# Layer-1 attention values issued in groups of four units instead of two

## The chip, the cores and the metric

The kernel runs as one program on all 8 NeuronCores of one Trainium2 chip. Each core computes its own half of one of four images, with no traffic between cores. The metric is the device time of the slowest core, in microseconds (us); lower is better.

## The reference

Two pre-normalised attention blocks, each with a residual, on x of shape (4, 32, 32, 768), 12 heads of 64 channels:

```python
# layer 0: full attention over 1024 tokens, with relative position biases
x = x + L0(_gn(x), Wq, bq, Wk, bk, Wv, bv, Wp, bp, rel_h, rel_w)
# layer 1: each token attends to a 7 x 7 neighbourhood (clipped at the border)
x = x + L1(_gn(x), qkv_w, out_w)

def L1(x, qkv_w, out_w):
    qkv = einsum('nsd,fd->nsf', x, qkv_w)
    q, k, v = split into 12 heads of 64
    scores = einsum('bnse,bnske->bnsk', q, k[neighbours]) / sqrt(64)
    attn = softmax(scores)
    o = einsum('bnsk,bnske->bnse', attn, v[neighbours])
    return einsum('nsd,fd->nsf', o, out_w)
```

## The kernel before

Every engine has its program written out by hand, and semaphores order them. The change touches one stage alone, layer 1's attention, on the 512 query tokens (16 rows) that a core owns and 608 keys.

The stage goes over 6 pairs of heads (p = 0 to 5), and in each pair over 5 units (u = 0 to 4), 30 units in all; n = 5p + u is a unit's number. A unit is one tile of up to 128 keys against the queries that can see it. Its two heads lie side by side. The widths of u = 0 to 4 are 352, 320, 224, 224 and 96 queries.

- TensorE, `scores(1, p, u)`, L1524: eight products with 64 rows each (two heads, four parts: three of the split q and k, one of the bias), into one of the two slots of `score` in PSUM, which alternate. Before it starts, it waits for `prob_ok` of unit n - 2 (L1541), whose exponential empties the slot.
- ScalarE, `exponential`, L898: reads the slot and writes `prob`, a ring of P_SLOTS = 6 slots. It waits for the scores of n, and for the values and the additions of n - 6.
- TensorE, `values(1, p, u)`, L1582: prob times v, fp32, 64 columns per head, into a bank of `lot` which belongs to the pair; a pair's first values wait for the output copy of pair p - 2 (L1578).
- VectorE, `begin_sums(p)`, L1184: copies the first-seen queries of units 0, 1 and 2 into `acc`; GpSimd, L782, adds the rest, one addition for each of units 1 to 4.
- TensorE, `shift(1, p + 1)`, L1492, after the scores of u = 2: turns the row maxima of the next pair; VectorE's `shift`, L1138, queued behind the three copies of `begin_sums(p)`, subtracts them from the mask.
- TensorE, `sums(1, p - 1, 0)`, L1596, after u = 3: the softmax denominators of the pair before. It waits for GpSimd's additions and, in `banks_free()`, for VectorE's `shift`.
- ScalarE, `out_copy(1, p, 0)`, L847: copies a pair's output out of PSUM once its last values are done; `sums_copy`, L854, the denominators; `out_hi`, L865, the high part of the normalised output.

TensorE's order in the stage is the loop at the end of its program: `scores` of unit n, and after every odd n > 1 the values of units n - 3 and n - 2; after the loop the values of 28 and 29. In layer 0 the same engine takes values in groups of GROUPED = 4. After the stage TensorE computes the output projection (L1374 to L1376), with `sums` of the last pair inside it.

Of the kernel before, what the change touches and what calls it, by code (L numbers as in the profile page):

```python
# [38 lines left out]
PAIRS = HEADS // 2  # L39
# [22 lines left out]
UNITS = (2 * QT, KEY_T)  # L62
ADDS = (2 * QT - 2, KEY_T - 1)
PARTS = (2, 1)
GROUPED = 4
# [17 lines left out]
def centre(i):  # L83

    return min(max(i, RADIUS), SIDE - 1 - RADIUS)


def query_span(key_tile):

    rows = range(4 * key_tile, 4 * key_tile + 4)  # L90
    near = [i for i in range(SIDE) if any(abs(centre(i) - r) <= RADIUS for r in rows)]
    return near[0] * SIDE, min((near[-1] + 1) * SIDE, OWN)
# [8 lines left out]
def unit_at(layer, u):  # L101

    if layer == 0:
        return u % QT, u // QT * HALF, (u // QT + 1) * HALF
    t = ORDER[1][u]
    return t, *query_span(t)


def keys_of(f, t):

    end = min((t + 1) * 128, SPAN[f])
    return slice(t * 128, end), end - t * 128


def seen_and_new(u):

    _, a, b = unit_at(1, u)
    seen = max([0] + [unit_at(1, e)[2] for e in range(u)])
    return (a, min(b, seen)), (max(a, seen), b)
# [60 lines left out]
def units_before(f, p):  # L180
    return f * PAIRS * UNITS[0] + p * UNITS[f]


def unit_no(f, p, u):
    return units_before(f, p) + u + 1
# [29 lines left out]
def part_no(f, p, h):  # L215
    return f * PAIRS * PARTS[0] + p * PARTS[f] + h + 1


def last_part(f, p):
    return part_no(f, p, PARTS[f] - 1)  # L220
# [12 lines left out]
def columns_of(f, h):  # L233

    return slice(h * HALF, (h + 1) * HALF)
# [43 lines left out]
def rows_of(h):  # L279
    return slice(64 * h, 64 * h + 64)  # L280
# [18 lines left out]
def build(nc, x_in, w_in, bqk_in, bv_in, bp_in, rel_in, onehot_src, block_in, mask_in, group_src, ident_in,  # L299
# [236 lines left out]
    def o_raw_at(f, p, cols):  # L536

        return (kept1 if f else kept)[:, 2 * p, cols]
# [24 lines left out]
    with nc.Block() as block:  # L563
# [169 lines left out]
        def _(gp):  # L733
# [17 lines left out]
            for f in range(LAYERS):  # L751
                for p in range(PAIRS):
                    for u in range(UNITS[f]):
                        ug = units_before(f, p) + u
                        t, a, b = unit_at(f, u)
                        now = prob[:, ug % P_SLOTS, :, 0:b - a]
                        before = adds_before(f, p)
# [33 lines left out]
        def _(act):  # L791
            def weight_hi(f, c):

                s = slot_of(f, c)
                act.wait_ge(raw_in[s], 16 * len(loads_until(f, c)))
                nc.scalar.activation(w_hi[s][:, :, :], raw[s][:, :, :], ACT.Copy).then_inc(w_hi_ok, 1)  # L796
# [41 lines left out]
            def out_copy(f, p, h):  # L838


                if f == 0:
                    act.wait_ge(pv_done, unit_no(f, p, (h + 1) * QT - 1))
                    act.wait_ge(score_ok, unit_no(f, p, 11 + 4 * h))
                else:
                    act.wait_ge(pv_done, unit_no(f, p, UNITS[1] - 1))
                src = lot[:, 2 + p % 2 if f else 3, :]
                nc.scalar.activation(o_raw_at(f, p, columns_of(f, h)), src, ACT.Copy).then_inc(out_copied, 1)  # L847

            def sums_copy(f, p, h):

                act.wait_ge(sum_mm, part_no(f, p, h))
                if part_no(f, p, h) > 2:
                    act.wait_ge(recip_ok, part_no(f, p, h) - 2)
                nc.scalar.activation(sums4[:, turn(f, p, h), :], lot[:, sums_bank(f, p, h), 0:CHUNK],  # L854
                                     ACT.Copy).then_inc(sums_out, 1)

            def out_hi(f, p, h):

                act.wait_ge(scaled, part_no(f, p, h))
                cols = columns_of(f, h)  # L860
                dst, src = o_halves(f, p, cols)[0], o_raw_at(f, p, cols)
                if f == 0:
                    nc.scalar.activation(dst, src, ACT.Identity, bias=bv[:, p:p + 1]).then_inc(o_hi_ok, 1)
                else:
                    nc.scalar.activation(dst, src, ACT.Copy).then_inc(o_hi_ok, 1)  # L865
# [23 lines left out]
            def exponential(f, p, u):  # L889

                ug = units_before(f, p) + u
                t, a, b = unit_at(f, u)
                keys = keys_of(f, t)[1]
                act.wait_ge(score_ok, ug + 1)
                if ug >= P_SLOTS:
                    act.wait_ge(pv_done, ug + 1 - P_SLOTS)
                    act.wait_ge(added, add_no(*EVERY_UNIT[ug - P_SLOTS]))
                nc.scalar.activation(prob_at(ug, keys, b - a), score[0:keys, slot_at_unit(f, ug), :, 0:b - a],  # L898
                                     ACT.Exp, scale=SCALE).then_inc(prob_ok, 1)
# [7 lines left out]
            for j in range(TILES):  # L907
# [8 lines left out]
                if 2 <= j < PAIRS + 2:  # L916
                    p = j - 2
# [88 lines left out]
            for p in range(PAIRS):  # L1006
                for u in range(UNITS[1]):
                    exponential(1, p, u)
                    if u == 2 and p:
                        out_copy(1, p - 1, 0)  # L1010
                    if u == 4 and p:
                        sums_copy(1, p - 1, 0)
                        if p >= LATE:
                            out_hi(1, p - LATE, 0)
                    if (p, u) == (1, 0):
                        weight_hi(1, CHUNKS - 1)
# [354 lines left out]
        def _(pe):  # L1371
# [114 lines left out]
            def shift(f, p):  # L1486

                pe.wait_ge(wide_ok, pair_no(f, p))
                maxima_read()
                banks_free()  # L1490
                for t in range(OWN_QT if f else QT):
                    last = nc.tensor.matmul(mx_all[:, t * 128:(t + 1) * 128],  # L1492
                                            wide_at(f, p)[:, t // 2, t % 2 * 128:t % 2 * 128 + 128],
                                            ident[:, :], start=True, stop=True)
                last.then_inc(shift_mm, 1)
                shifts_issued[0] += 1
# [67 lines left out]
            def values(f, p, u):  # L1564

                t, a, b = unit_at(f, u)
                keys = keys_of(f, t)[1]
                ug = units_before(f, p) + u
                pe.wait_ge(prob_ok, ug + 1)
                if f == 0:  # L1570
                    bank, first, final = 3, t == 0, t == QT - 1
                    before = part_no(f, p, u // QT) - 1
                    if first and before:
                        pe.wait_ge(out_copied, before)
                else:
                    bank, first, final = 2 + p % 2, u == 0, u == UNITS[1] - 1
                    if first:
                        pe.wait_ge(out_copied, part_no(f, p - 2, 0) if p > 1 else last_part(0, LAST))  # L1578
                        pe.wait_ge(max_ok, maxima_issued[0])
                at = 0 if f == 0 else a  # L1580
                for h in range(2):
                    last = nc.tensor.matmul(  # L1582
                        lot[rows_of(h), bank, at:at + b - a],
                        (v1 if f else v)[0:keys, t, p * 128 + 64 * h:p * 128 + 64 * h + 64],
                        prob[0:keys, ug % P_SLOTS, h, 0:b - a],
                        start=first, stop=final, skip_group_check=(f == 1))
                last.then_inc(pv_done, 1)

            def sums(f, p, h):

                pe.wait_ge(added, adds_before(f, p) + ((QT - 1) * (h + 1) if f == 0 else ADDS[1]))
                banks_free()
                maxima_read()
                for n in range(4):
                    a = n % 2 * CHUNK
                    last = nc.tensor.matmul(lot[32 * n:32 * n + 32, sums_bank(f, p, h), 0:CHUNK], ones[:, :],  # L1596
                                            acc_at(f, p)[:, n // 2, a:a + CHUNK], start=True, stop=True)
                last.then_inc(sum_mm, 1)
                sums_issued[0] += 1
# [204 lines left out]
            every = [(p, u) for p in range(PAIRS) for u in range(UNITS[1])]  # L1804
            for n, (p, u) in enumerate(every):
                scores(1, p, u)
                if n % 2 and n > 1:
                    values(1, *every[n - 3])
                    values(1, *every[n - 2])
                if u == 2 and p < LAST:  # L1810
                    shift(1, p + 1)
                if u == 3 and p:
                    sums(1, p - 1, 0)
# [104 lines left out]
```

## Time and profile before

| What | us |
|---|---|
| median of 3 runs | 681.18 (680.71 to 742.99) |
| the profiled execution, its time | 681.59 |
| its span, core 4 (the slowest) | 679.8 |
| spans of cores 0 to 7 | 678.2, 675.9, 678.3, 673.6, 679.8, 674.0, 678.8, 676.3 |
| granted clock of cores 0 to 7, mean | 0.990, 0.990, 0.987, 0.992, 0.987, 0.992, 0.987, 0.992 |
| TensorE busy on core 4 | 655.5 (96%) |
| ScalarE, VectorE, GpSimd busy | 275.9 (41%), 373.3 (55%), 243.6 (36%) |

The span runs from the first to the last instruction of a core; the execution's time is 1.8 us longer. One of the three runs, 742.99, stands far above the other two; the median is not touched by it. Times in the rows below are microseconds from the start of the span of the core named.

### The profile page before, as it was taken

The numbers are of one execution on the slowest core, as the hardware profiler recorded it, in microseconds if no ns is written. First come the engines' busy times: TensorE is split into PE (matmuls) and PEld (weight loads), VectorE is DVE, ScalarE is ACT, GpSimd is POOL, SyncE is SP. The second block draws the span as 40 slices with busy tenths as digits, with TensorE's granted clock in tenths as the row PEclk, the third lists the DMA queues.
The fourth block names the chain that finished last, engine by engine and source line by source line (L and its number), as shares of the span: only waits on it lengthen the run. The fifth ranks groups of instructions, "written<-read, shape, count | busy, mean of one in ns | idle before, by whom it ended". The sixth has DMA issues, their size and how long they took to land.

```text
span 679.8 us, 10396 instructions; the slowest of 8 cores (673.6 to 679.8 us)
## 1 busy us (share of the span) xinstructions
PE 655.5 (96%) x4186; PEld 477.0 (70%) x4186; DVE 373.3 (55%) x467; ACT 275.9 (41%) x323; POOL 243.6 (36%) x117
## 2 busy tenths in 40 slices
PE   7899899999999999999999999898999999999998
PEld 2587677888997556556555565456888988996676
DVE  4754334245416677767776674372566455515753
ACT  0433334421255737657476455550024221235530
POOL 0200000000007768787888778991011000004620
PEclk9899999999999999999999999998999999998999
DMA  8211544111015225143351235524051121120112
GB/s 247 82 48 63 139 171 170 47 48 47 9 24 88 38 57 91 35 77 56 69 86 25 51 53 151 113 92 143 1 202 47 47 83 59 47 80 23 40 47 94
DMA packets 48335, 52.46 MB, mean 77 GB/s; under 512 B 31264, under 2 KB 36384, under 8 KB 48288
## 3 DMA queue, kind: packets, MB, share of 16 engines
q1 hardware_dynamic: 47904, 51.53, 29.0%
q8 instruction: 34, 0.56, 0.4%
q10 hardware_dynamic: 384, 0.26, 0.1%
q14 instruction: 13, 0.11, 0.0%
HBM read 29.75 MB, written 7.86 MB: 55 GB/s over the span
## 4 chain that ended last, share of the span: by engine, by line
PE 82%; POOL 6%; DVE 4%; DMA 3%; ACT 3%; issue 1%; SPq 0%; POOLq 0%; ACTq 0%
PE score L1524 14%; PE score L1374 13%; PE lot L1582 13%; PE score L1375 12%; PE score L1376 12%; PE lot L1447 9%; POOL acc L770 6%; DMA xin<-x_t 2%; PE lot L1596 2%; PE lot L1492 1%; DMA raw<-weights 1%; PE lot L1374 1%; PE lot L1375 1%; PE lot L1376 1%; PE lot L1411 1%
## 5 line engine op out<-in xcount | busy, mean ns | idle before, releaser
L770 POOL TENSOR_TENSOR acc<-acc,prob 128x1024 f32<-128x1024 f32 x72 | 181.3, 2518 | 11.7 <-ACT prob L898 1.9
L898 ACT ACTIVATE prob<-score 128x1024 f32<-128x1024 f32 (+4 forms) x126 | 114.5, 917 | 86.3 <-PE score L1524 85.4
L1112 DVE TENSOR_REDUCE max_part<-lot 128x1 f32<-128x512 f32 x160 | 102.5, 682 | 50.5 <-PE lot L1447 48.9
L1524 PE MATMUL score<-q_hi,k_both 64*128 64x512 f32 (+4 forms) x504 | 108.4, 386 | 2.5 <-ACT prob L898 2.5
L770 POOL TENSOR_TENSOR acc<-prob 128x1024 f32<-128x1024 f32 x12 | 29.0, 2416 | 215.6 <-ACT prob L898 183.5
L1582 PE MATMUL lot<-prob,v 128*64 128x512 f32 (+4 forms) x504 | 104.5, 552 | 0.0
L1524 PEld LDWEIGHTS score<-q_hi,k_both 64*128 64x128 f32 (+1 forms) x504 | 64.5, 185 | 24.3 <-ACT prob L898 9.8
L1447 PE MATMUL lot<-k_both,q_hi 64*128 64x512 f32 (+2 forms) x240 | 76.2, 403 | 2.6 <-DVE max_part L1112 1.8
L1026 DVE TENSOR_TENSOR w_lo<-raw,w_hi 128x1536 fp32r<-128x1536 f32 x22 | 42.0, 1908 | 61.9 <-ACT w_hi L796 61.9
L1524 PE MATMUL score<-q_lo,k_both 64*128 64x512 f32 (+4 forms) x252 | 71.5, 365 | 0.0
L1582 PEld LDWEIGHTS lot<-prob,v 128*64 128x64 f32 (+1 forms) x504 | 32.6, 138 | 52.8 <-issue 46.7
L1447 PE MATMUL lot<-onehot,b_hi 64*128 64x512 f32 x192 | 65.0, 391 | 0.0
L782 POOL TENSOR_TENSOR acc<-acc,prob 128x384 f32<-128x384 f32 (+2 forms) x24 | 23.9, 997 | 114.6 <-DVE acc L1184 109.9
L1374 PE MATMUL score<-in_b,w_hi 128*128 128x512 f32 x136 | 54.0, 397 | 0.1
L796 ACT ACTIVATE w_hi<-raw 128x1536 fp32r<-128x1536 f32 x24 | 35.5, 1480 | 45.7 <-DMA raw<-weights 45.7
L1447 PEld LDWEIGHTS lot<-k_both,q_hi 64*128 64x128 f32 x240 | 37.0, 184 | 23.1 <-issue 12.3
L1375 PE MATMUL score<-in_a,w_hi 128*128 128x512 f32 x136 | 53.0, 390 | 0.0
L1376 PE MATMUL score<-in_b,w_lo 128*128 128x512 f32 x136 | 52.9, 389 | 0.0
L1154 DVE RECIPROCAL recip<-sums 128x256 f32<-128x256 f32 x18 | 31.5, 1748 | 31.4 <-ACT sums L854 31.4
L886 ACT ACTIVATE v<-score 128x256 f32<-128x256 f32 (+1 forms) x39 | 15.0, 384 | 70.4 <-PE score L1376 70.3
L1374 PE MATMUL score<-w_hi,in_b 128*128 128x256 f32 x144 | 41.6, 289 | 0.0
L1375 PE MATMUL score<-w_lo,in_b 128*128 128x256 f32 x144 | 40.7, 283 | 0.0
(132 smaller groups left out, 1347.1 us busy)
## 6 DMA issues: line engine op xcount, KB each, us to landing
raw<-weights SPq DMA_DIRECT2D x24, 768.0 KB, 4.8
g_mem<-g SPq DMA_DIRECT2D x6, 1024.0 KB, 4.6
kept<-recip SPq DMA_DIRECT2D x136, 32.0 KB, 1.9
packed<-b_hi SPq DMA_DIRECT2D x60, 64.0 KB, 2.4
packed<-b_lo SPq DMA_DIRECT2D x60, 64.0 KB, 2.4
xin<-x_t SPq DMA_DIRECT2D x6, 512.0 KB, 9.3
xr<-x_t SPq DMA_DIRECT2D x6, 512.0 KB, 5.4
b_lo_raw<-g_mem SPq DMA_DIRECT2D x12, 128.0 KB, 3.1
```

The source lines that it names most:

```text
L770: nc.gpsimd.tensor_tensor(acc[:, :, :], with_, now, ALU.add).then_inc(added, 1)
L796: nc.scalar.activation(w_hi[s][:, :, :], raw[s][:, :, :], ACT.Copy).then_inc(w_hi_ok, 1)
L898: nc.scalar.activation(prob_at(ug, keys, b - a), score[0:keys, slot_at_unit(f, ug), :, 0:b - a], ACT.Exp, scale=SCALE).then_inc(prob_ok, 1)
L1026: nc.vector.tensor_tensor(w_lo[s][:, :, :], raw[s][:, :, :], w_hi[s][:, :, :].bitcast(F32), ALU.subtract).then_inc(w_lo_ok, 1)
L1112: nc.vector.reduce_max(max_part[:, t, part, h:h + 1], lot[:, (2 * n + h) % 3, :], AX.X)\
L1154: nc.vector.reciprocal(recip4[:, n, :], sums4[:, n, :]).then_inc(recip_ok, 1)
L1374: nc.tensor.matmul(out, w[0], a[0], start=first, stop=False)
L1375: nc.tensor.matmul(out, w[0], a[1], start=False, stop=False)
L1376: return nc.tensor.matmul(out, w[1], a[0], start=False, stop=last)
L1447: return nc.tensor.matmul(lot[:, bank, 0:b - a], w, x, start=(e == 0), stop=(e == 1))
L1524: return nc.tensor.matmul(out_of(h), w, x, start=(k == 0), stop=(k == parts - 1))
L1582: last = nc.tensor.matmul(lot[rows_of(h), bank, at:at + b - a], (v1 if f else v)[0:keys, t, p * 128 + 64 * h:p * 128 + 64 * h + 64], prob[ ...
```

## The change

TensorE: after the scores of unit n = 5, 9, 13, ..., 29 (n % 4 == 1) it takes the values of the four units n - 5 to n - 2. The values of 28 and 29 still follow the loop, right behind the group of n = 29. Groups thus stand at 7 places instead of 14; every product is the same as before.

ScalarE: the output copy of pair q stood behind the exponential of u = 2 of pair q + 1 (n = 7, 12, 17, 22, 27). It now stands behind the exponential of `copied_after(q)`, the unit whose scores the group with the pair's last values follows: n = 9, 13, 17, 21, 29.

```diff
+def copied_after(p):
+
+    done = (p + 1) * UNITS[1] - 1
+    return next(n for n in range(done + 2, PAIRS * UNITS[1]) if n % GROUPED == 1)
 ...
                 for u in range(UNITS[1]):
                     exponential(1, p, u)
-                    if u == 2 and p:
-                        out_copy(1, p - 1, 0)
+                    for q in range(PAIRS - 1):
+                        if p * UNITS[1] + u == copied_after(q):
+                            out_copy(1, q, 0)
 ...
             for n, (p, u) in enumerate(every):
                 scores(1, p, u)
-                if n % 2 and n > 1:
-                    values(1, *every[n - 3])
-                    values(1, *every[n - 2])
+                if n % GROUPED == 1 and n > 1:
+                    for e in range(n - GROUPED - 1, n - 1):
+                        values(1, *every[e])
```

## Rows read from the trace of the kernel before

**Rows 1.** The page, part 4: the chain that ended last, shares of the span by engine.

```profile
PE 82%; POOL 6%; DVE 4%; DMA 3%; ACT 3%; issue 1%; SPq 0%; POOLq 0%; ACTq 0%
```

**Rows 2.** Stretches of core 4: busy time, granted clock (PEclk), DMA share, GB/s.

```profile
608.60:650.90 42.30, 40.86 (x423) 27.11 (x421) 27.45 (x39) 24.74 (x46) 22.16 (x23) 0.96 0.14 42
613.00:616.50 3.50, 3.50 (x24) 1.73 (x24) 1.54 (x4) 0.54 (x1) 2.93 (x3) 0.54 0.00 0
```

**Rows 3.** The same stretch on core 2.

```profile
613.00:616.50 3.50, 3.50 (x40) 2.21 (x38) 1.70 (x5) 1.40 (x3) 2.78 (x3) 1.00 0.00 0
```

**Rows 4.** Timeline, TensorE: start, duration of the first, line, operation, [idle before].

```profile
611.38 0.48 PE L1524 MATMUL score<-q_hi,k_both 64*128 64x224 f32 x4 [1.06 <-ACT prob L898]
...
613.24 2.50 PE L1582 MATMUL lot<-prob,v 128*64 128x352 f32 x8
...
618.23 0.56 PE L1524 MATMUL score<-q_hi,k_both 64*128 64x320 f32 x4
...
618.91 0.39 PE L1524 MATMUL score<-q_hi,k_both 64*128 64x224 f32 x4
...
619.45 0.98 PE L1582 MATMUL lot<-prob,v 96*64 96x96 f32 x8
620.36 0.66 PE L1492 MATMUL lot<-ident,wide 128*128 128x128 f32 x4
620.95 0.48 PE L1524 MATMUL score<-q_hi,k_both 64*128 64x224 f32 x4
...
621.85 0.64 PE L1596 MATMUL lot<-acc,ones 128*32 128x256 f32 x8 [0.19 <-issue]
622.41 0.37 PE L1524 MATMUL score<-q_hi,k_both 64*96 64x96 f32 x4
...
622.88 1.14 PE L1582 MATMUL lot<-prob,v 128*64 128x320 f32 x8
623.95 0.59 PE L1524 MATMUL score<-q_hi,k_both 64*128 64x352 f32 x4
...
624.70 0.46 PE L1524 MATMUL score<-q_hi,k_both 64*128 64x320 f32 x4
...
625.38 0.77 PE L1582 MATMUL lot<-prob,v 128*64 128x224 f32 x8
...
630.16 0.55 PE L1524 MATMUL score<-q_hi,k_both 64*128 64x352 f32 x4
...
630.97 0.98 PE L1582 MATMUL lot<-prob,v 128*64 128x224 f32 x8
...
639.72 0.48 PE L1524 MATMUL score<-q_hi,k_both 64*128 64x224 f32 x4
...
650.94 0.50 PE L1374 MATMUL score<-q_hi,w_hi 128*128 128x512 f32 x1
```

**Rows 5.** Groups on ScalarE, 608 to 651 us, shapes apart.

```profile
L898 ACT ACTIVATE prob<-score 128x448 f32<-128x448 f32 x12 | 6.5, 543 | 4.3 <-PE score L1524 4.3
L898 ACT ACTIVATE prob<-score 128x704 f32<-128x704 f32 x6 | 4.5, 751 | 1.9 <-PE score L1524 1.8
L898 ACT ACTIVATE prob<-score 128x640 f32<-128x640 f32 x6 | 4.2, 699 | 1.6 <-PE score L1524 1.6
```

**Rows 6.** Timeline, ScalarE.

```profile
610.58 1.33 ACT L898 ACTIVATE prob<-score 128x704 f32<-128x704 f32 x2
...
621.70 0.54 ACT L898 ACTIVATE prob<-score 128x448 f32<-128x448 f32 x1 [0.63 <-PE score L1524]
```

**Rows 7.** Timeline, VectorE.

```profile
641.04 1.01 DVE L1184 COPY acc<-prob 128x64 f32<-128x64 f32 x1 [0.19 <-ACT prob L898]
641.98 0.67 DVE L1138 TENSOR_TENSOR b_hi<-b_lo,lot 128x512 fp32r<-128x512 f32 x1
```

**Rows 8.** Timeline, GpSimd: the last sums of the stage.

```profile
649.41 3.41 POOL L782 TENSOR_TENSOR acc<-acc,prob 128x384 f32<-128x384 f32 x3 [0.17 <-POOL acc L782]
```

**Rows 9.** Timeline, TensorE: the last product of the sums.

```profile
653.90 0.64 PE L1596 MATMUL lot<-acc,ones 128*32 128x256 f32 x8
```

## The prediction

> **What bounds the kernel now.** I read the chain that ended last first: TensorE holds 82% of the span, no other engine more than 6% [rows 1]. Then the stage that the change touches. It lasts some 42 us of the 679.8, until the output projection starts at 650.94 [rows 4], and TensorE is busy in 40.9 of the 42.3 us around it, ScalarE in 24.7, VectorE in 27.5, GpSimd in 22.2 [rows 2]. So the stage ends when TensorE's list of work ends, and behind it stands the output projection, again TensorE's. What counts is how long TensorE takes for the same products in the new order: the filling and draining at each change of kind of product, and every wait for ScalarE or VectorE. Third, TensorE's own timeline, where both can be seen [rows 4]. All numbers are core 4's, the slowest.
>
> **Lengths of the pieces**, start to start. Scores of 320 queries behind values take 0.68 (618.23 to 618.91), the same behind other scores and ahead of values also 0.68 (624.70 to 625.38), and 0.54 is one of 224 (618.91 to 619.45), again with one change of kind [rows 4]. So a 320 unit is 0.58, and each end at which the kind changes adds 0.10; a 224 unit is 0.45. A 96 unit with both ends took 0.47 (622.41 to 622.88), so 0.28 without. One of 352 took 0.75 with its front end (623.95 to 624.70) and 0.81 with its far end behind a 96 unit (630.16 to 630.97): 0.65 or, there, 0.71 [rows 4]. A group of values of 448 columns (96 + 352) takes 0.91 (619.45 to 620.36), one of 544 columns 1.07 (622.88 to 623.95): 1.67 ns a column and 0.16 to fill [rows 4].
>
> **The change, part by part.**
>
> *Seven places for values fall away* (n = 3, 7, 11, 15, 19, 23, 27). The columns stay, so each gives back its fill of 0.16 and, where scores then follow scores directly, 0.10 at either end: 0.36. That holds at five. At n = 7 a shift and at n = 23 the sums follow, so that the scores are left in any case: 0.16. Sum 5 x 0.36 + 2 x 0.16 = 2.1 us gained. Only this term is sure.
>
> *Scores now run four in a row, with two slots.* Scores of n wait for the exponential of n - 2. The round trip: an exponential starts 0.75 after the start of a 224 unit of 0.55 (620.95 to 621.70), thus 0.20 behind the unit's end [rows 4, 6]; it takes 0.75, 0.70 or 0.54 for widths 352, 320, 224 [rows 5]; the scores that wait start 0.05 behind it (610.58 + 0.75 to 611.38) [rows 4, 6]. Today values stand in between and cover that, except at n = 2, where TensorE idles 1.06 us. Now I go through the runs:
> - n = 5 waits for 3: 0.55 + 0.20 + 0.54 + 0.05 = 1.34 behind the start of unit 3, TensorE has 0.55 + 0.28 of work: 0.5 idle.
> - n = 12 waits for 10: 0.74 + 0.20 + 0.75 + 0.05 = 1.74, work of units 10 and 11 is 1.32: 0.4 idle.
> - n = 17 waits for 15: 0.71 + 0.20 + 0.75 + 0.05 = 1.71, work 0.71 + 0.58: 0.4 idle.
> - n = 28 waits for 26: 0.68 + 0.20 + 0.70 + 0.05 = 1.63, work 0.68 + 0.45 (pair 5 has no shift to cover it): 0.5 idle.
> - At n = 8, 9, 13, 23, 24 a shift (0.59) or the sums stand in between, and at 16 and 21 the unit two before is the short one: nothing.
>
> Sum 1.8 us, and 0.1 to fill again behind each, 0.4.
>
> *The sums wait for VectorE's shift.* From the scores of u = 2 the chain is exponential, VectorE's last copy of the three, its shift, and then the sums. In pair 4 it took 2.93 us (639.72 to the end of the row at 641.98), and that copy of 64 elements took 1.01 in it [rows 4, 7]; had it taken a third of that, the chain would be 2.3. TensorE has 0.65 + 0.59 + 0.65 = 1.9 of its own between. Today values stand inside (pairs 2 and 4) or ahead of the shift (1 and 3), and the wait is at most 0.27 (621.85 less 620.95 less 0.63) [rows 4]. In the new order nothing stands inside for pairs 1 and 4, and nothing right ahead of the shift either: a wait of 0.5 to 1.1 in each, 0.3 of which pair 1 has already. Pairs 2 and 3 stay as they are. Sum 0.8 to 1.9; I take 1.3, between the ends, because whether the copy meets GpSimd's first addition is a matter of a tenth of a microsecond.
>
> *The output copies.* Each goes behind the exponential of its own group, and while ScalarE waits there TensorE is at values; the next exponential has no scores to read yet. At n = 21 the pair's last values are the fourth of the group, and the copy (0.6) holds up the exponential of 22 by at most 0.2, which the shift covers. The first values of a pair need the copy of two pairs before, one group or more earlier. Cost 0; uncovered it would be 0.6 once or twice. The ring of six prob slots: the exponential of n needs the values of n - 6, and the group at n - 1 or earlier holds them. No wait.
>
> *The end.* The group at n = 29 and the values of 28 and 29 are one block of 1312 columns, 2.35 us, ahead of the output projection. The last additions end at 652.82, and the sums that need them start at 653.90, so there is 1.1 us to spare [rows 8, 9]; TensorE's part from unit 26 on gets no more than 0.4 shorter, so the spare stays. No transfer is moved.
>
> **Sum.** -2.1 + 1.8 + 0.4 + 1.3 = +1.4 us. On core 4 the clock takes something off: from 613.0 to 616.5 it was granted 0.54 (1.2 GHz for most of it) [rows 2], behind the idle 1.06 us at 611.38, and the group of 672 columns at 613.24 has a busy time of 2.50, where the rate above gives 1.28 [rows 4]. Core 2 kept 1.00 in the same stretch [rows 3]. A wait that falls into that stretch (n = 5) loses nothing to the slow clock: 0.2 to 0.3 off. That gives +1.2 us: the profiled execution would go from 681.59 to 682.8, its span from 679.8 to 681.0, and the median of 681.18 to 682.4. The terms' own bounds give +0.7 to +2.1, or 681.9 to 683.3. All of this is far inside 2% (13.6 us), about what a measurement of this kernel can tell from no change.
>
> **Rivals.**
>
> *The two slots don't bind (faster).* If the exponential ends 0.4 to 0.5 us earlier against TensorE than I work out, the waits at n = 5, 12, 17, 28 vanish, and the 2.1 of gain is left with only the sums against it: -2.1 to -0.8, 679.1 to 680.4. It decides at n = 12: a round trip under 1.3 us instead of 1.74. For it: the modelled ends of matmuls. Against it: the start of every exponential here follows its scores by the same 0.2, and the one place where scores run in a row today, n = 2, does wait. Chance 0.13.
>
> *The clock falls again (slower).* The new idle spots of 0.4 to 1.1 us are of the size of the one that preceded the fall on core 4. The stretch of 3.5 us at 0.54 lost 3.5 x 0.46 = 1.6 us [rows 2]. One or two more falls on the core that decides: 684.0 to 685.6. All six new spots (four rounds of the slots, two sums) would make 6 x 1.6 = 9.8 us, 692.2. For it: the fall at the start. Against it: core 2 had the same idle spot and no fall [rows 3], and the new spots are shorter and far apart. Chance 0.15, of which 0.02 is for all six. The Trainium skill ("TensorE: Matmul & The Clock Gate", A second HAM failure mode: psum-queue depth-cycling) tells of a kernel in which short idle spots between groups of matmuls, at the change of PSUM banks, made the clock swing between its two levels; by that rule the time is that of the six falls, and this trace agrees with it at n = 2 alone.
>
> *It does nothing that shows.* Gains and waits cancel within 0.5 us: 680.7 to 681.7, chance 0.12.
>
> My forecast has the remaining 0.60. The range 679.2 to 685.0 takes in nearly all of these cases. Beyond 2% on either side I know only an unforeseen block: faster 0.01, same 0.96, slower 0.03.
>
> **What would show it.** In the profile after: seven groups of values, each with a fill of 0.16; TensorE idle 0.4 to 0.5 ahead of the scores of n = 5, 12, 17 and 28, released by ScalarE; sums of pairs 1 and 4 0.5 us or more behind the scores ahead of them; the stage from unit 0 to the first output product about 1.4 us longer on cores whose clock stays at 1.00. It is wrong if scores in a row show no idle time, if a copy on ScalarE holds up exponentials, or if the granted clock falls at a new place.

## The result and the profile after

The changed kernel takes 682.25 us (median of 15 runs, 681.42 to 694.72) against 681.18 (15 runs): the ratio is 1.0019, with a 95% interval of 1.0011 to 1.0028, or +1.3 us (0.7 to 1.9). Forecast were 682.4 and +1.2. The ratios leave out runs in which the cores of a die ran at a lower granted clock; a kernel below without a ratio had at most two other runs, and the first comparison of five_late had none, so that its figure says nothing of the kernel.

The one profiled execution took 681.65 us and its slowest core 679.9, against 681.59 and 679.8 before; 682.8 and 681.0 were forecast, so for this execution the forecast missed. A single execution is too coarse for 1.3 us: in the profile after, the stage begins anywhere from 602.5 to 608.1 us on the eight cores, in the one before from 603.1 to 609.0.

The useful measure is finer: the stage, from the first product of the scores of unit 0 to the first product of the output projection. It repeats to a few hundredths of a microsecond on all cores whose granted clock stays at 1.00 in it.

| Stage, us | clock at 1.00 | cores with a fall of the clock |
|---|---|---|
| before | 40.51 to 40.53 (cores 0, 2, 3, 7) | 42.10 to 42.12 (1, 4, 5, 6) |
| after | 41.85 to 41.86 (1, 3, 4, 5) | 43.36 to 43.45 (0, 2, 7), 44.75 (6) |

So the stage got 1.34 us longer where the clock stays up, and 1.25 to 1.34 where it falls once (43.36 to 43.45 against 42.11); that is the change of the kernel's time, within its interval. The place to look is a core without a fall. These are TensorE's rows on core 1 of the changed kernel, the spots that the prediction named; L1531 are scores, L1589 values, L1499 the shift, L1603 the sums, L1381 the output projection, and the bracket is the idle time ahead and its releaser.

```profile
607.63 0.59 PE L1531 MATMUL score<-q_hi,k_both 64*128 64x352 f32 x4
...
611.96 0.29 PE L1531 MATMUL score<-q_hi,k_both 64*96 64x96 f32 x4
...
612.76 0.59 PE L1531 MATMUL score<-q_hi,k_both 64*128 64x352 f32 x4 [0.34 <-ACT prob L904]
...
617.45 0.48 PE L1531 MATMUL score<-q_hi,k_both 64*128 64x224 f32 x4
...
618.60 0.64 PE L1603 MATMUL lot<-acc,ones 128*32 128x256 f32 x8 [0.44 <-issue]
...
622.21 0.46 PE L1531 MATMUL score<-q_hi,k_both 64*128 64x320 f32 x4
...
623.23 0.48 PE L1531 MATMUL score<-q_hi,k_both 64*128 64x224 f32 x4 [0.26 <-ACT prob L904]
...
623.87 0.66 PE L1499 MATMUL lot<-ident,wide 128*128 128x128 f32 x4
...
628.58 0.45 PE L1531 MATMUL score<-q_hi,k_both 64*128 64x320 f32 x4
...
629.60 0.48 PE L1531 MATMUL score<-q_hi,k_both 64*128 64x224 f32 x4 [0.27 <-ACT prob L904]
...
630.23 1.74 PE L1589 MATMUL lot<-prob,v 128*64 128x224 f32 x16
...
632.49 0.48 PE L1531 MATMUL score<-q_hi,k_both 64*128 64x224 f32 x4
...
633.39 0.64 PE L1603 MATMUL lot<-acc,ones 128*32 128x256 f32 x8 [0.19 <-POOL acc L788]
...
638.56 0.48 PE L1531 MATMUL score<-q_hi,k_both 64*128 64x224 f32 x4
...
640.00 0.64 PE L1603 MATMUL lot<-acc,ones 128*32 128x256 f32 x8 [0.73 <-POOL acc L788]
...
644.48 0.38 PE L1531 MATMUL score<-q_hi,k_both 64*128 64x224 f32 x4
...
645.44 0.48 PE L1531 MATMUL score<-q_hi,k_both 64*128 64x224 f32 x4 [0.36 <-ACT prob L904]
...
646.08 0.64 PE L1603 MATMUL lot<-acc,ones 128*32 128x256 f32 x8
...
649.49 0.50 PE L1381 MATMUL score<-q_hi,w_hi 128*128 128x512 f32 x1
```

The second number of a timeline row runs from the start of the first of the merged instructions to the end of the last; it is not the duration of the first, as [rows 4] is headed. The lengths here are therefore read start to start, as the prediction did with [rows 4]. From 622.21 to 623.23 are 1.02 us for unit 11, which takes 0.59 when nothing holds up what follows: 0.43 of waiting ahead of unit 12, named as ScalarE's. The bracket says 0.26 only, because the modelled ends of the matmuls reach into the gap. In the same way 0.80 less 0.28 (from 611.96) gives 0.52 ahead of unit 5, 1.02 less 0.59 (from 628.58) 0.43 ahead of unit 17, 0.96 less 0.43 (from 644.48) 0.53 ahead of unit 28. The scores behind such a gap are longer too, by 0.10 (623.23 to 623.87 is 0.64, not 0.53) at units 12, 17 and 28, and by 0.04 at unit 5. What released unit 12 is on ScalarE: two exponentials from 622.42 on, of which the first, of unit 10, takes the 0.75 of its width [rows 5] and ends at 623.17, and the scores start 0.06 behind it.

```profile
622.42 1.35 ACT L904 ACTIVATE prob<-score 128x704 f32<-128x704 f32 x2 [1.48 <-PE score L1531]
```

The sums start at 618.60, 1.15 behind the scores of unit 8, where 0.63 is their length: 0.52 of waiting, where it was 0.26 in [rows 4]. In pair 4 it is 640.00 less 638.56 less 0.64: 0.80, where values stood before. The row calls GpSimd the releaser, but VectorE's shift ended at 639.90 (0.68 from 639.22), 0.10 ahead of the sums.

```profile
638.65 0.65 DVE L1191 COPY acc<-prob 128x64 f32<-128x64 f32 x1 [0.55 <-ACT prob L904]
639.22 0.68 DVE L1145 TENSOR_TENSOR b_hi<-b_lo,lot 128x512 fp32r<-128x512 f32 x1
```

The next lines give a stretch, the busy times of TensorE, its weight loads, VectorE, ScalarE and GpSimd, the granted clock, the DMA share and GB/s. First the whole stage on core 1, then a stretch at its start on core 6, the slowest of all (span 679.9):

```profile
607.60:649.50 41.90, 38.25 (x422) 26.80 (x421) 27.54 (x39) 25.18 (x46) 22.64 (x23) 1.00 0.15 44
```

```profile
611.00:617.00 6.00, 5.73 (x28) 3.08 (x28) 1.69 (x3) 2.62 (x4) 3.47 (x4) 0.50 0.00 0
```

Core 6 was granted 0.50 over six microseconds, where [rows 2] has 0.54 over three and a half. Its stage is 2.9 us longer than core 1's; a usual fall costs 1.5 to 1.6. Core 0 is one with a usual fall. Its unit 5 starts at 609.66, behind the wait for its slot, and the clock is still whole up to 609.58:

```profile
604.53:609.58 5.05, 3.74 (x45) 3.16 (x44) 3.15 (x6) 4.04 (x7) 0.61 (x1) 1.00 0.47 156
609.66:613.00 3.34, 3.34 (x16) 1.96 (x18) 1.35 (x2) 1.92 (x3) 2.88 (x4) 0.50 0.00 0
```

### The profile page after: what moved, and what is told of

Same layout as the page of the kernel before. It is cut to its first block, busy times and chain, and to the rows that moved or that the text cites. A ratio compares the mean times of both kernels' runs of the same rounds, so it can differ in the third digit from the quotient of the medians.

```text
span 679.9 us, 10396 instructions; the slowest of 8 cores (674.8 to 679.9 us)
## 1 busy us (share of the span) xinstructions
PE 655.0 (96%) x4186; PEld 478.5 (70%) x4186; DVE 371.7 (55%) x467; ACT 276.2 (41%) x323; POOL 242.9 (36%) x117
## 4 chain that ended last, share of the span: by engine, by line
PE 81%; POOL 6%; DVE 4%; ACT 3%; DMA 3%; issue 1%; SPq 0%; POOLq 0%; ACTq 0%
PE score L1531 14%; PE score L1381 13%; PE lot L1589 12%; PE score L1382 12%; PE score L1383 12%; PE lot L1454 9%; POOL acc L776 6%; DMA xin<-x_t 2%; PE lot L1603 2%; PE lot L1499 1%; PE lot L1381 1%; DMA raw<-weights 1%; PE lot L1382 1%; PE lot L1383 1%; PE lot L1418 1%
## 5 line engine op out<-in xcount | busy, mean ns | idle before, releaser
L1531 PE MATMUL score<-q_hi,k_both 64*128 64x512 f32 (+4 forms) x504 | 108.4, 387 | 3.6 <-ACT prob L904 3.6
L1589 PE MATMUL lot<-prob,v 128*64 128x512 f32 (+4 forms) x504 | 103.7, 554 | 0.0
L1531 PEld LDWEIGHTS score<-q_hi,k_both 64*128 64x128 f32 (+1 forms) x504 | 64.7, 185 | 23.8 <-ACT prob L904 10.0
L1531 PE MATMUL score<-q_lo,k_both 64*128 64x512 f32 (+4 forms) x252 | 71.6, 366 | 0.0
L1589 PEld LDWEIGHTS lot<-prob,v 128*64 128x64 f32 (+1 forms) x504 | 33.5, 139 | 53.9 <-issue 47.6
L1381 PE MATMUL score<-in_b,w_hi 128*128 128x512 f32 x136 | 53.7, 395 | 0.1
L1381 PE MATMUL score<-w_hi,in_b 128*128 128x256 f32 x144 | 41.6, 289 | 0.0
```

What stands on the lines that cost most here:

```text
L1381: nc.tensor.matmul(out, w[0], a[0], start=first, stop=False)
L1531: return nc.tensor.matmul(out_of(h), w, x, start=(k == 0), stop=(k == parts - 1))
L1589: last = nc.tensor.matmul(lot[rows_of(h), bank, at:at + b - a], (v1 if f else v)[0:keys, t, p * 128 + 64 * h:p * 128 + 64 * h + 64], prob[ ...
```

## The experiments

Stage lengths on cores with the clock at 1.00, and the ratio of the kernel's time to that of the kernel before:

| Kernel | stage, us | ratio (95%) | cores of 8 with a fall at the stage's start |
|---|---|---|---|
| before | 40.51 | | 4 |
| after | 41.86 | 1.0019 (1.0011 to 1.0028) | 4 |
| copies_only | 40.51 | 1.0011 (1.0000 to 1.0022) | 2 |
| short_after | 39.52 | 0.9987 (0.9976 to 0.9998) | 2 |
| short_before | 40.51 | 1.0005 (0.9994 to 1.0015) | 3 |
| sums_free_after | 40.27 | 0.9999 (0.9987 to 1.0010) | 2 |
| sums_free_before | 39.98 | | 1 |
| free_short_after | 38.43 | | 2 |
| groups_of_one | 43.47 | | 0 |
| late_before | 40.31 | 0.9994 (0.9977 to 1.0011) | 0 |
| five | 38.04 to 38.10 | 0.9961 (0.9943 to 0.9979) | 0 |
| five_late | 38.01 | 0.9948 (0.9931 to 0.9965) | 0 (16 cores) |

**The copies alone.**

```diff
-                    if u == 2 and p:
-                        out_copy(1, p - 1, 0)
+                    for q in range(PAIRS - 1):
+                        if p * UNITS[1] + u == copied_after(q):
+                            out_copy(1, q, 0)
```

> The kernel before with the output copies alone moved (behind the exponentials of units 9, 13, 17, 21, 29); groups of values stay at two. The measure is the stage from the scores of unit 0 to the first product of the output projection, on cores whose clock stays at 1.00: 40.51 us before, 41.86 with the whole change. My theory (waits of TensorE in the longer runs of scores): the copies cost nothing, 40.5 (40.4 to 40.7), total time as before. Rival (the moved copies hold up exponentials on ScalarE): a good part of the 1.35 us shows here, 41.2 or more.

Measured: 40.51 us, the same to a hundredth. The copies' new place costs nothing with groups of two. The kernel's own ratio, 1.0011, touches 1 at its lower end; the stage says that it isn't the stage.

**The waits for a slot of the scores**, taken away by shortening the four exponentials that set them, in the changed kernel and in the one before.

```diff
+SHORT = (3, 10, 15, 26)
 ...
+                if f and ug - units_before(1, 0) in SHORT:
+                    b = a + 32
                 nc.scalar.activation(prob_at(ug, keys, b - a), score[0:keys, slot_at_unit(f, ug), :, 0:b - a],
                                      ACT.Exp, scale=SCALE).then_inc(prob_ok, 1)
```

The cut leaves out that GpSimd clears two slots of `prob` ahead of the stage, for which the exponential of unit 3 waits.

> The whole change, but the exponentials of units 3, 10, 15 and 26 take only 32 of their queries per head, so that they end 0.35 to 0.55 us sooner (the softmax of those units is left incomplete; GpSimd clears two prob slots ahead of the stage). The wait of TensorE for the slot of the scores is what these four set. My theory: the waits of 0.43 to 0.52 us ahead of units 12, 17 and 28 vanish, with 0.1 each to fill again, and of the 0.52 ahead of unit 5 some 0.2 is left: the stage goes from 41.86 to 39.9 (39.7 to 40.2), below the 40.51 of before. Rival (the waits are not what costs, but the order of products on TensorE or the sums' wait for VectorE): 41.5 or more.

> The kernel before with the same four exponentials shortened (the softmax of those units is left incomplete). In it values stand between these units and the scores that need their slot. My theory: the stage stays at 40.5 (40.4 to 40.6). Rival (shorter exponentials help anywhere, by less work on ScalarE): it falls by 1 us or more, as in the changed kernel.

Measured: 39.52, below the expected range, and 40.51. With the four waits gone, but for a rest of 0.21 ahead of unit 5 and 0.05 ahead of unit 28, the same change makes the stage 1.0 us shorter instead of 1.3 longer; without groups of four the shortening does nothing. TensorE's rows on core 1 (unit 10 at 622.30, then 11, 12; 26 at 643.10, then 27, 28) have no bracket of idle time any more:

```profile
622.30 0.59 PE L1539 MATMUL score<-q_hi,k_both 64*128 64x352 f32 x4
...
623.05 0.45 PE L1539 MATMUL score<-q_hi,k_both 64*128 64x320 f32 x4
...
623.64 0.38 PE L1539 MATMUL score<-q_hi,k_both 64*128 64x224 f32 x4
...
624.17 0.66 PE L1507 MATMUL lot<-ident,wide 128*128 128x128 f32 x4
...
643.10 0.56 PE L1539 MATMUL score<-q_hi,k_both 64*128 64x320 f32 x4
...
643.79 0.38 PE L1539 MATMUL score<-q_hi,k_both 64*128 64x224 f32 x4
...
644.27 0.48 PE L1539 MATMUL score<-q_hi,k_both 64*128 64x224 f32 x4
...
644.90 0.64 PE L1611 MATMUL lot<-acc,ones 128*32 128x256 f32 x8
```

Unit 11 takes 0.59 and unit 12 0.53, where they took 1.02 and 0.64; unit 27 takes 0.48 where it took 0.96. The step was 2.34, more than the 1.96 expected: in pair 4 the sums also waited only 0.35 instead of 0.80. There VectorE's three copies (1.01 us from 637.61) were done about when GpSimd's first addition began (638.47); in the changed kernel the last copy ran beside it. That this is the cause was not tried by itself. So 0.45 of the 2.34 are not the slots' waits but this one. The last copy of VectorE and GpSimd's first addition in short_after:

```profile
638.42 0.20 DVE L1199 COPY acc<-prob 128x64 f32<-128x64 f32 x1
```

```profile
638.47 1.02 POOL L790 TENSOR_TENSOR acc<-acc,prob 128x384 f32<-128x384 f32 x1 [2.53 <-ACT prob L912]
```

In the changed kernel such an addition runs from 638.25 to 639.25, over most of the copy at 638.65:

```profile
638.25 1.00 POOL L788 TENSOR_TENSOR acc<-acc,prob 128x384 f32<-128x384 f32 x1 [2.26 <-DVE acc L1191]
```

**The sums' wait for VectorE.** Shift and sums use different banks of `lot`, so that the wait can go in layer 1.

```diff
-                banks_free()
+                if f == 0:
+                    banks_free()
+                elif sums_issued[0]:
+                    pe.wait_ge(sums_out, sums_issued[0])
```

> The whole change, but in layer 1 the products of the sums no longer wait for VectorE's shift (it reads another PSUM bank than the one that the sums write). My theory: the waits ahead of the sums of pairs 1, 3 and 4 (0.49, 0.25 and 0.80 us in the changed kernel's trace) vanish, and little comes back elsewhere: the stage goes from 41.86 to 40.3 (40.2 to 40.6). Rival (GpSimd's additions are what the sums wait for, as the trace names them at two of the three): 41.4 to 41.9, or 41.86 unchanged.

> The kernel before with the sums of layer 1 not waiting for VectorE's shift. My theory: two waits of 0.27 us go (pairs 1 and 3): the stage from 40.51 to 40.0 (39.9 to 40.1). With the same edit the changed kernel gave 40.27, so that 0.3 us of the change's loss would be left, by the slots' waits alone. Rival (another engine stands right behind the shift): 40.3 or more.

Measured: 40.27 (1.59 less; the three waits read off above are 0.52, 0.27 and 0.80, together 1.59) and 39.98 (0.53 less, two waits of 0.26). So the change had added 1.06 us to this wait. The sums now follow the scores of units 8 and 23 at once, on core 0:

```profile
616.18 0.48 PE L1531 MATMUL score<-q_hi,k_both 64*128 64x224 f32 x4
...
616.82 0.64 PE L1606 MATMUL lot<-acc,ones 128*32 128x256 f32 x8
...
636.51 0.48 PE L1531 MATMUL score<-q_hi,k_both 64*128 64x224 f32 x4
...
637.15 0.64 PE L1606 MATMUL lot<-acc,ones 128*32 128x256 f32 x8
```

0.64 from either row of scores to its sums. GpSimd was not what they waited for, whatever the rows of the changed kernel name.

**Both at once**, to see the gain of the seven places by itself.

> The changed kernel with both edits: the sums don't wait for VectorE's shift, and the exponentials of units 3, 10, 15 and 26 take 32 queries per head (their softmax left incomplete). What is left against the kernel before without that wait (39.98) is the gain of the seven places alone, 2.1 us by the prediction, less a rest of waiting ahead of unit 5. If the terms add: 41.86 - 1.59 - 1.89 = 38.4 us (38.2 to 38.6), a gain of 1.6 us. If the gain is the whole 2.1: 37.9. If other waits come up behind those removed: 39 or more.

Measured: 38.43. The terms add. Against 39.98, the kernel before without its waits for VectorE, that is a gain of 1.55 us. The trace still has a rest of waiting in it, 0.20 ahead of unit 5 and 0.05 ahead of unit 28, and 0.04 and 0.10 to fill behind them, so the places are worth 1.9 to 2.0.

**Groups of one**, the same term in the other direction.

```diff
-                if n % 2 and n > 1:
-                    values(1, *every[n - 3])
+                if n > 1:
                     values(1, *every[n - 2])
```

> The kernel before with the values of one unit at a time (behind the scores of unit n those of n - 2): 14 more places for values, same products. My theory of the gain (0.16 us to fill a group, 0.10 at each end where scores would follow scores): 8 x 0.36 + 6 x 0.16 = 3.8 us more, less 0.5 for the two waits of the sums that values now cover: the stage goes from 40.51 to 43.8 us (43.3 to 44.3). Rival (the change of kind costs TensorE little, and the 2.1 us of gain were never there): under 41.5.

Measured: 43.47 us, 2.96 more for fourteen places more and 0.5 less of the sums' wait: 3.5 us for 14 places, 0.25 each, where 3.8 were expected. The products are the same and the order alone is different, so that the price of a place is shown in both directions.

**A better order.** The wide units 0 and 1 are the ones whose exponentials are too long for the next but one scores. Values can cover exactly that spot: one group of five for each pair, behind unit 1.

```diff
-                if n % 2 and n > 1:
-                    values(1, *every[n - 3])
-                    values(1, *every[n - 2])
-                if u == 2 and p < LAST:
+                if u == 1 and p:
+                    for e in range(n - 6, n - 1):
+                        values(1, *every[e])
+                if u == 1 and p < LAST:
                     shift(1, p + 1)
                 if u == 3 and p:
                     sums(1, p - 1, 0)
-            values(1, *every[-2])
-            values(1, *every[-1])
+            for e in range(-5, 0):
+                values(1, *every[e])
```

With it the output copies stand at u = 1 and the sums don't wait for the shift.

> Groups of five, one for each pair, behind the scores of u = 1 (n = 6, 11, ..., 26), the last five after the loop; the shift stands right behind the group, the sums stay behind u = 3 and don't wait for VectorE's shift; output copies behind the exponential of u = 1. No scores then wait for a slot from unit 6 on: the wide units 0 and 1 are followed by values, the narrow ones by the sums. My theory: the fills and ends saved (eight places fewer than before) come without waits: stage 37.4 us (37.0 to 38.0), the kernel 3.1 us faster than before, 678.0 (ratio 0.9955). Rival (longer runs of scores always wait, whatever stands where): 40 or more. Rival (additions on GpSimd, now further behind, hold up prob slots or the sums): TensorE idle ahead of the sums, 38.5 to 40.

Measured: 38.04 to 38.10, and the kernel is 0.9961 of the one before (2.7 us faster). This is above the expected range of 37.0 to 38.0. Against 39.98, the kernel before without the sums' wait, the order is worth 1.9 us of the stage; the other 0.53 are that wait. In the rows of core 5, the pair from unit 10 on runs as worked out, but unit 2 still starts 2.55 us into the stage, as before (the exponential of unit 0 sets it; I had let it come earlier), and unit 25 takes 1.21 instead of 0.71 (636.58 to 637.79), since its bias part (637.52) waits for VectorE's shift, which ends at 637.47. Unit 15 takes 0.17 more than its 0.71.

```profile
608.38 0.66 PE L1492 MATMUL lot<-ident,wide 128*128 128x128 f32 x4
609.51 0.48 PE L1524 MATMUL score<-q_hi,k_both 64*128 64x224 f32 x4 [0.47 <-ACT prob L898]
...
617.78 0.55 PE L1524 MATMUL score<-q_hi,k_both 64*128 64x352 f32 x4
...
618.49 0.45 PE L1524 MATMUL score<-q_hi,k_both 64*128 64x320 f32 x4
...
619.16 2.27 PE L1582 MATMUL lot<-prob,v 128*64 128x352 f32 x20
621.37 0.66 PE L1492 MATMUL lot<-ident,wide 128*128 128x128 f32 x4
621.96 0.48 PE L1524 MATMUL score<-q_hi,k_both 64*128 64x224 f32 x4
...
622.50 0.38 PE L1524 MATMUL score<-q_hi,k_both 64*128 64x224 f32 x4
...
623.04 0.64 PE L1599 MATMUL lot<-acc,ones 128*32 128x256 f32 x8
...
636.58 0.55 PE L1524 MATMUL score<-q_hi,k_both 64*128 64x352 f32 x4
...
637.52 0.43 PE L1524 MATMUL score<-b_hi,onehot 64*128 64x352 f32 x2 [0.23 <-DVE b_hi L1138]
637.79 0.45 PE L1524 MATMUL score<-q_hi,k_both 64*128 64x320 f32 x4
```

**The idle spot at the stage's start.** In every trace so far but that of five, where the shift fills part of the spot and 0.47 are left, TensorE idles 1.06 us ahead of unit 2: a rounding of weights (1.48 us on ScalarE) stands ahead of the first exponential. Moved, with groups of five and with groups of two:

```diff
-O_WEIGHTS = {..., 2 * KEY_T + 1: QK_CHUNKS + 3, 3 * KEY_T - 1: QK_CHUNKS + 4}
+O_WEIGHTS = {..., 2 * KEY_T + 1: QK_CHUNKS + 3}
 ...
-                    if (p, u) == (1, 0):
-                        weight_hi(1, CHUNKS - 1)
+                    if (p, u) in ((0, 4), (2, 1)):
+                        weight_hi(1, CHUNKS - 2 + (p > 0))
 ...
-                if p == 1:
-                    weight_lo(1, CHUNKS - 1)
+                if p in (0, 2):
+                    weight_lo(1, CHUNKS - 2 + (p > 0))
```

> As five, and ScalarE's rounding of the weights of chunk 10, which stood ahead of the first exponential (1.48 us), moves behind the exponential of unit 4, that of chunk 11 behind unit 11, with VectorE's parts behind them. TensorE's idle spot of 1.06 us ahead of unit 2 should shrink to under 0.3. My theory: stage 37.1 (36.8 to 37.8), and no fall of the granted clock at the start of the stage on any core, where 2 to 5 of 8 cores had one so far, for 1.6 us and more: some 1 us more off the kernel's time, 676.8. Rival (the clock falls by what the stage itself does, not by that idle spot): falls on 2 or more cores as before. Rival (the weights then come late for the output projection): TensorE idle behind the stage.

> Groups of five with the weights moved, against the kernel before, once more, since the first comparison had no undisturbed runs of it. The profile had the stage at 38.01 us on all cores and no fall of the clock. Theory: 2.5 us by the stage and up to 1.6 for the falls that no longer hit the slowest core: 677.5 (ratio 0.9945, 0.993 to 0.996). Rival (the move of the weights costs behind the stage what it gives in it): as five alone, 0.996, or above it.

> The kernel before with one edit: the rounding of the weights of chunk 10, which stands ahead of the first exponential, moves behind the exponential of unit 4 (that of chunk 11 behind unit 11). Groups stay at two. TensorE's idle spot ahead of unit 2 shrinks from 1.06 to about 0.2 us: stage 39.7 (39.5 to 40.1) instead of 40.51. Theory (the clock falls at the start of the stage because of that idle spot): 0 cores of 8 with a fall. Rival (it is the small products of the stage's start, or the length of the runs of scores): 2 to 4 cores of 8 as in the kernels with groups of two so far.

Measured: stage 38.01 in both profiles of five_late, above the expected range of 36.8 to 37.8, and a ratio of 0.9948 in the second comparison (3.5 us faster, 2.4 to 4.7), the lowest of the study. (The first comparison is recorded as 1.0187, 1.0142 to 1.0231, with times of 692.75 to 694.28 us.) The stage itself gained under 0.1 over five, and the two ratios overlap, so that a gain of the move is not shown. The time was won at one spot and lost at others: on core 3 of the second profile unit 2 starts 2.01 us into the stage and unit 25 takes 0.71, but units 10 and 20 take 1.09 and 1.02 instead of 0.71, and unit 14 waits 0.33 for its slot.

```profile
616.02 0.55 PE L1524 MATMUL score<-q_hi,k_both 64*128 64x352 f32 x4
...
617.11 0.46 PE L1524 MATMUL score<-q_hi,k_both 64*128 64x320 f32 x4
```

With groups of two the stage is 40.31, outside the expected 39.5 to 40.1: unit 2 comes 0.8 sooner, as the row shows, but the roundings now stand between exponentials, and 0.2 ahead of unit 7, 0.1 behind it and 0.3 ahead of the sums of pair 3 come back. On core 3:

```profile
607.20 0.59 PE L1524 MATMUL score<-q_hi,k_both 64*128 64x352 f32 x4
...
608.96 0.48 PE L1524 MATMUL score<-q_hi,k_both 64*128 64x224 f32 x4 [0.26 <-ACT prob L898]
```

No core of these three profiles, nor of five, has a fall of the clock: 0 of 32. In the nine profiles whose idle spot is 1.06 us it is 20 of 72 cores, 0 to 4 of 8 in each. late_before differs from the kernel before in the move alone, and has 0 of 8 where the kernels with groups of two and the spot have 10 of 32. That points to the idle spot as part of what brings the fall, but eight cores don't prove it, and the spot doesn't always bring one: groups_of_one has it and 0 of 8.

## Why the prediction was right, and where it was not

*The stage is TensorE's.* Right: 1.34 us in the stage is the 1.3 us of the kernel.

*Gain of the seven places, 2.1 us.* From the changed kernel's own trace: waits of 1.91 us at four units, 0.34 to fill behind them, 1.06 more ahead of the sums, together 3.31, and the stage grew by 1.34: the gain was 1.97. free_short_after gives 1.9 to 2.0 as well. Slightly too large; where a wide unit follows one of 96 the saving is 0.29 and not 0.36.

*Waits for a slot, 1.8 us and 0.4.* Right in place and size: 0.5, 0.4, 0.4, 0.5 were forecast, 0.52, 0.43, 0.43, 0.53 are there, and short_after shows the cause. The 0.4 to fill behind them was 0.34.

*The sums' wait, 0.8 to 1.9, taken as 1.3.* It was 1.06, in the places named: 0.26 more in pair 1 and 0.80 in pair 4. VectorE's last copy met GpSimd only in part (0.65 in the row at 638.65, between the 1.01 of [rows 7] and a third of that). The term was 0.24 too large. Its lower end was also too high by the prediction's own rows: a chain of 2.3 less 1.9 leaves 0.4 for each pair, so 0.5 and not 0.8 in all.

*The output copies, 0.* Shown by copies_only for groups of two; in the changed kernel none of the waits read off is theirs.

*The clock takes 0.2 to 0.3 off on cores with a fall.* This step failed. The stage with a usual fall grew by 1.25 to 1.34, against 1.34 without a fall: under 0.1 off. A fall costs 1.5 to 1.6 there, as before. The step took the wait ahead of unit 5 to lie inside the slow stretch; in the changed kernel it is over when the fall begins on the three cores with a usual one (core 0: 1.00 up to 609.58, unit 5 at 609.66), and it is still 0.33 in the bracket.

*The sum.* By the stage it was +1.4 against 1.34, and the closeness is partly luck: the gain was 0.13 too large, the slots' waits 0.11 too small, the refilling 0.06 and the sums' wait 0.24 too large, and these errors cancel. The 0.2 taken off for the clock has no support, and the kernel's time, known to 0.7 to 1.9, can't tell +1.2 from +1.4. The bounds of +0.7 to +2.1 aren't what the terms give either: these are +0.9 to +2.0 ahead of the clock's part, with the lower end of the sums' wait taken as 0.8.

*The rivals.* "The two slots don't bind" is refuted by the four gaps. "It does nothing that shows" is refuted by the stage, and by the lower end of the kernel's interval, 0.7 us. "The clock falls again": in the two kernels with the change's order of products and all waits for slots (after, sums_free_after), 16 cores, no fall stands at a new place, and the number of cores with one (6 of 16) is within what kernels of the old order have (10 of 32 in before, copies_only, short_before, sums_free_before). But one fall lasted twice as long, on core 6, and made that core the slowest of the profiled execution: without the 1.3 us beyond a usual fall its span would be 678.6, below core 5's 678.8. Whether the change makes falls likelier stays open. Over the executions on record in which every core's mean clock is 0.98 or more, from several comparisons, a core's mean span grew from 676.4 (43 executions) to 678.0 us (14), by 1.6 with a standard error of 0.2, and its mean clock went from 0.9899 to 0.9892, with one of 0.0003. That is a hint of a few more falls, not a proof. (The price of all six falls in the prediction, 9.8 us, should be 6 x 1.6 = 9.6.) The Trainium skill ("TensorE: Matmul & The Clock Gate", A second HAM failure mode: psum-queue depth-cycling) would have had the new idle spots cost falls of their own; on these 16 cores there is none behind those of 0.3 to 0.8 us after unit 5.

## What to carry to other kernels

Fewer changes between kinds of matmul are worth a countable sum (0.16 to 0.36 us a place here), but the work taken out from between was also the cover for the slots' round trip: before regrouping, add up scores, exponential and hand-over for each slot and compare it with TensorE's work in between. Put the groups behind the units with the longest round trip, not at a fixed count. And ask of each wait whether the two sides share a bank at all: one that didn't had cost 0.5 us before and 1.6 after.

## What the runs showed of the hardware

- A fall of the granted clock to 0.50 at the start of the stage costs 1.5 to 1.6 us, and once 2.9. It hit 20 of 72 cores where TensorE had idled 1.06 us shortly before, and 0 of 32 where it had idled 0.5 or less; the kernels differ in other things too.
- The releaser named for a matmul that waits on several semaphores can be the wrong engine: GpSimd was named ahead of the sums, and removing the wait for VectorE removed all of the gap.
- A copy of 64 elements on VectorE took 1.01 us in [rows 7] and 0.65 in the changed kernel, with GpSimd at its additions, and 0.20 in short_after, where an addition began only 0.05 after it; the difference decides how late the shift behind it comes. That GpSimd is the reason was not tried by itself.
